# A decoder's expert mixture: when the owners of tiles are read, and which engine copies which weights

## The diff under test

Four things. The reads of eight owners were aligned so that those of all quarters fell on the same tiles (k = 0, 8, 16, ...); each quarter now has its own turn. ScalarE's copy of quarter 1's large down weight becomes a third DMA of SyncE, which reads its owners ahead of its wait. The up weights of tile 0 are copied before ScalarE and VectorE wait for the tile's rows. GpSimd clears the padding after two gathers instead of before the first.

```diff
--- before.py
+++ after.py
@@ -1970,7 +1970,7 @@
         fetched = [st.sem("ex_fetched%d" % i) for i in range(2)]
         s = {n: st.sem("ex_" + n) for n in (
             "padded",
-            "w_in", "c_in", "w_out", "c_out",
+            "w_in", "c_in", "c_out",
             "turned", "copied_low", "copied_high", "hidden", "gated", "acted", "downed", "ycopied",
             "weighted", "spread", "scaled", "added", "shifted", "applied")}
         came = [st.sem("co_came%d" % t) for t in range(NT)]
@@ -1979,15 +1979,15 @@
 
         block = stack.enter_context(nc.Block())
 
-        def owner_of(owners, engine, table, count, k, q):
+        def owner_of(owners, engine, table, count, k, q, turn=0):
 
             n = q * NTILE + k
-            at = n - n % 8
+            at = q * NTILE + min(NTILE - 8, max(0, k - (k + turn) % 8))
             if (table.name, at) not in owners:
                 owners[table.name, at] = nc.values_load_multi_w_load_instructions(
                     table[0:1, at:at + 8], engines=(engine,), min_val=0, max_val=count - 1,
                     skip_runtime_bounds_check_because="route takes the minimum with count - 1")[1]
-            return owners[table.name, at][n % 8]
+            return owners[table.name, at][n - at]
 
         def lagging(k, lag):
 
@@ -2002,12 +2002,12 @@
 
         @block.gpsimd
         def _(pool):
-            for n in range(2):
-                last = pool.memset(a[:, n, 0, :], 0.0)
-            last.then_inc(s["padded"], 1)
-
             pool.wait_ge(in_rows, 16)
             for k in range(NTILE + LAG):
+                if k == 2:
+                    for n in range(2):
+                        last = pool.memset(a[:, n, 0, :], 0.0)
+                    last.then_inc(s["padded"], 1)
                 if k < NTILE:
                     need(pool, s["turned"], 2 * (k - 3))
                     pool.indirect_dma_start(
@@ -2027,11 +2027,11 @@
             owners = {}
             sp.wait_ge(loads["w_out"], 16)
             for j in range(NTILE):
+                held = [owner_of(owners, mybir.EngineType.SP, tiles.owner, NE, j, q, 3 * (q - 1)) for q in (1, 2, 3)]
                 need(sp, s["downed"], j - 1)
-                for q in (2, 3):
-                    e = owner_of(owners, mybir.EngineType.SP, tiles.owner, NE, k=j, q=q)
-                    sp.dma_start(w_out[0:INTER, j % 2, q - 1, :],
-                                 W.w_out[0:INTER, bass.ds(e, 1), :].rearrange("p a n -> p (a n)")
+                for n in range(3):
+                    sp.dma_start(w_out[0:INTER, j % 2, n, :],
+                                 W.w_out[0:INTER, bass.ds(held[n], 1), :].rearrange("p a n -> p (a n)")
                                  ).then_inc(fetched[j % 2], 16)
             for v in range(4):
                 sp.wait_ge(scattered[v], 16 * (NTILE // 4))
@@ -2104,8 +2104,7 @@
                     if j == 0:
                         pe.wait_ge(loads["w_out"], 16)
                         pe.wait_ge(loads["c_out"], 16)
-                    pe.wait_ge(s["w_out"], j + 1)
-                    pe.wait_ge(fetched[j % 2], 32 * (j // 2 + 1))
+                    pe.wait_ge(fetched[j % 2], 48 * (j // 2 + 1))
                     for q in range(4):
                         mine = slice(q * Q, (q + 1) * Q)
                         w = (W.w_out[0:INTER, bass.ds(e, 1), :].rearrange("p a n -> p (a n)") if q == 0
@@ -2134,32 +2133,30 @@
 
         @block.scalar
         def _(act):
-            owners, held = {}, {}
+            owners = {}
             act.wait_ge(loads["w_in"], 16)
-            act.wait_ge(loads["w_out"], 16)
+
+            def fill(k):
+                need(act, s["hidden"], k - 1)
+                for q in (1, 2, 3):
+                    e = owner_of(owners, mybir.EngineType.Activation, tiles.owner, NE, k, q, 3 * (q - 1))
+                    nc.scalar.activation(w_in[:, k % 2, q - 1], W.w_in[:, bass.ds(e * KD, KD), :],
+                                         ACT.Copy).then_inc(s["w_in"], 1)
+
+            fill(0)
             for k in range(NTILE + 3):
                 act.wait_ge(s["turned"], 2 * k + 1)
                 need(act, s["hidden"], min(k - 1, NTILE))
                 need(act, s["downed"], k - 4)
                 nc.scalar.activation(*halves(k, 0), ACT.Copy).then_inc(s["copied_low"], 1)
-                if k < NTILE:
-                    held[k] = [owner_of(owners, mybir.EngineType.Activation, tiles.owner, NE, k, q)
-                               for q in (1, 2, 3)]
-                    for n in range(3):
-                        nc.scalar.activation(w_in[:, k % 2, n], W.w_in[:, bass.ds(held[k][n] * KD, KD), :],
-                                             ACT.Copy).then_inc(s["w_in"], 1)
+                if 0 < k < NTILE:
+                    fill(k)
                 j = lagging(k, 1)
                 if j is not None:
                     act.wait_ge(s["hidden"], j + 1)
                     need(act, s["acted"], j - 1)
                     nc.scalar.activation(sg[:, j % 2, :], psG[:, j % 2, INTER:2 * INTER + CINTER],
                                          ACT.Silu).then_inc(s["gated"], 1)
-                j = lagging(k, 2)
-                if j is not None:
-                    need(act, s["downed"], j - 1)
-                    nc.scalar.activation(w_out[0:INTER, j % 2, 0, :],
-                                         W.w_out[0:INTER, bass.ds(held.pop(j)[0], 1), :].rearrange("p a n -> p (a n)"),
-                                         ACT.Copy).then_inc(s["w_out"], 1)
                 j = lagging(k, 3)
                 if j is not None:
                     act.wait_ge(s["downed"], j + 1)
@@ -2181,23 +2178,30 @@
 
         @block.vector
         def _(dve):
-            dve.wait_ge(s["padded"], 1)
             owners, held = {}, {}
             dve.wait_ge(loads["c_in"], 16)
-            dve.wait_ge(loads["c_out"], 16)
+
+            def fill(k):
+                held[k] = []
+                need(dve, s["hidden"], k - 1)
+                for q in (1, 2, 3):
+                    held[k].append(owner_of(owners, mybir.EngineType.DVE, tiles.chunk, NC, k, q, 3 * (q - 1)))
+                    nc.vector.tensor_copy(c_in[:, k % 2, q - 1],
+                                          W.c_in[:, bass.ds(held[k][-1] * KD, KD), :]).then_inc(s["c_in"], 1)
+
+            fill(0)
             for k in range(NTILE + 3):
                 dve.wait_ge(s["turned"], 2 * k + 2)
                 need(dve, s["hidden"], min(k - 1, NTILE))
                 need(dve, s["downed"], k - 4)
                 nc.vector.tensor_copy(*halves(k, 1)).then_inc(s["copied_high"], 1)
-                if k < NTILE:
-                    held[k] = [owner_of(owners, mybir.EngineType.DVE, tiles.chunk, NC, k, q) for q in (1, 2, 3)]
-                    need(dve, s["hidden"], k - 1)
-                    for n in range(3):
-                        nc.vector.tensor_copy(c_in[:, k % 2, n],
-                                              W.c_in[:, bass.ds(held[k][n] * KD, KD), :]).then_inc(s["c_in"], 1)
+                if 0 < k < NTILE:
+                    fill(k)
                 j = lagging(k, 1)
                 if j is not None:
+                    if j == 0:
+                        dve.wait_ge(s["padded"], 1)
+                        dve.wait_ge(loads["c_out"], 16)
                     dve.wait_ge(s["gated"], j + 1)
                     nc.vector.tensor_tensor(a[:, j % 2, 0, 0:INTER], psG[:, j % 2, 0:INTER],
                                             sg[:, j % 2, 0:INTER], ALU.mult)
```

## The computation

```python
def _moe(x2d, Wg, Wu, Wd, cw):
    g = jnp.einsum('th,ehi->eti', x2d, Wg)
    u = jnp.einsum('th,ehi->eti', x2d, Wu)
    a = jax.nn.silu(g) * u * cw.T[:, :, None]
    return jnp.einsum('eti,eih->th', a, Wd)
...
    _, sel = jax.lax.top_k(scores, TOP_K)
...
large = _moe(x, Wg, Wu, Wd, cw_large)
small = _moe(x, cWg, cWu, cWd, cw_small)
return (large + SMALL_SCALE * small).reshape(B, S, H)
```

## Baseline

| | |
|---|---|
| time, median of 3 | 812.45 us (810.34 to 812.76) |
| the profiled execution's own time | 810.87 us |
| its span | 809.1 us |
| mean granted TensorE clock | 0.959 |
| mixture, first up weights to last down weights | 650.90 to 777.3 us |
| ScalarE's copy of a large down weight, L2160 | x40, mean 405 ns |
| VectorE's copies of small down weights, L2212 | x114 up to 775 us, mean 286 ns |
| fetches of large down weights, L2033 | x80, 96 KB each |

### Profiler output for the unedited kernel

How to read it: one execution, slowest core, us unless ns; L and a number is a source line. 1 busy time by engine, 2 the same in 40 slices (tenths; PEclk the granted TensorE clock), 3 DMA queues, 4 the chain that set the end, 5 groups by cost and what they waited for, 6 DMA issues and landing times. The chain is left out here.

```text
span 809.1 us, 19661 instructions
## 1 busy us (share of the span) xinstructions
PE 719.5 (89%) x6512; PEld 469.1 (58%) x6512; DVE 585.2 (72%) x2061; ACT 462.9 (57%) x1488; POOL 394.9 (49%) x344
## 2 busy tenths in 40 slices
PE   6999898998779999999999999998895689999944
PEld 3766666666665444455556555787674545555523
DVE  2756877697796777799999998342346567778756
ACT  2378777675422100399999997100334377888844
POOL 4445654564002566677777776000730146777620
PEclk9999999999998999999999999999996589999987
DMA  9600000000001667610000000430368524454445
GB/s 319 223 2 2 1 2 1 2 1 1 1 1 31 168 154 189 168 37 2 2 2 2 2 2 2 190 149 21 107 251 217 155 80 140 142 159 144 142 123 180
DMA packets 41202, 71.13 MB, mean 88 GB/s; under 512 B 7872, under 2 KB 30028, under 8 KB 40240
## 3 DMA queue, kind: packets, MB, share of 16 engines
q1 hardware_dynamic: 29664, 49.27, 19.3%
q0 software_dynamic: 4896, 11.95, 5.0%
q10 hardware_dynamic: 6544, 8.67, 4.0%
HBM read 41.01 MB, written 9.84 MB: 63 GB/s over the span
## 5 line engine op out<-in xcount | busy, mean ns | idle before, releaser
L1432 ACT ACTIVATE a_room<-a_room,a_nm 128x257 f32<-128x257 f32 x256 | 126.9, 499 | 74.3 <-DVE a_nm L1269 74.1
L1473 POOL TENSOR_TENSOR a_room<-a_room,a_rd 128x1024 f32<-128x1024 f32 x64 | 121.1, 1893 | 46.7 <-DVE a_rd L1277 46.7
L1269 DVE CUSTOM_DVE_ANT_0 a_room<-a_ps,table,NSK 128x256 f32<-128x256 f32 x256 | 111.2, 472 | 0.8 <-PE a_ps L1125 0.8
L838 ACT ACTIVATE l_Pr<-l_Sm,l_nm 128x128 f32<-128x128 f32 (+1 forms) x192 | 88.3, 461 | 32.9 <-DVE l_nm L658 18.9
L924 POOL TENSOR_TENSOR l_Pr<-l_Pr,l_rd 128x256 f32<-128x256 f32 (+1 forms) x80 | 81.9, 1041 | 46.8 <-DVE l_rd L672 46.6
L1125 PEld LDWEIGHTS a_ps<-room 64*128 64x128 f32 x512 | 44.1, 186 | 53.2 <-DVE a_nm L1269 45.6
L1125 PE MATMUL a_ps<-room 64*128 64x256 f32 x512 | 72.3, 402 | 0.6 <-DVE a_nm L1269 0.5
L1247 DVE SCALAR_TENSOR_TENSOR a_room<-a_ps,BQK,table 128x512 f32<-128x512 f32 x80 | 56.4, 746 | 19.1 <-PE a_ps L1206 19.1
L1206 PE MATMUL a_ps<-a_room,W 128*128 128x512 f32 x160 | 69.7, 593 | 0.0
L1153 PE MATMUL a_psO<-a_room,room 128*64 128x512 f32 x256 | 68.8, 617 | 0.0
L2020 POOL DMA_INDIRECT pairs<-ex_y,ti_index x40 | 47.0, 1174 | 31.7 <-ACT ex_y L2167 22.1
(11 more groups left out here) (332 smaller groups left out, 1729.2 us busy)
## 6 DMA issues: line engine op xcount, KB each, us to landing
CT<-room SPq DMA_DIRECT2D x80, 96.0 KB
room<-a_room SPq DMA_DIRECT2D x96, 64.0 KB, 2.1
room<-a_room ACTq DMA_DIRECT2D x96, 64.0 KB, 2.1
room<-in_w_in SPq DMA_DIRECT2D x1, 6144.0 KB, 18.2
room<-in_c_in SPq DMA_DIRECT2D x1, 4096.0 KB, 15.4
room<-pairs SPq DMA_DIRECT2D x8, 512.0 KB, 7.5
W<-in_w SPq DMA_DIRECT2D x1, 3072.0 KB, 12.4
room<-in_w_out SPq DMA_DIRECT2D x1, 3072.0 KB, 20.2
```

The source lines that it names most:

```text
L838: nc.scalar.activation(Pr[:, t % 4, n, 0:n_keys], Sm[:, t % 2, n, 0:n_keys], ACT.Exp, bias=nm[:, t % 2, n:n + 1], scale=-1.0, accum_out=de ...
L1269: nc.vector.tensor_tensor_reduce(out=Sm[:, t % 2, n, 0:S], in0=psS(t)[:, n // 2, n % 2, :], in1=c["window"][:, n % 2, :], scale=-1.0, scal ...
L1432: nc.scalar.activation(Pr[:, t % 4, n, :], Sm[:, t % 2, n, :], ACT.Exp, bias=nm[:, t % 2, n:n + 1], scale=-1.0, accum_out=den[:, t % 2, n: ...
L1473: pool.tensor_tensor(p, p, rd[:, t % 2, :].unsqueeze(2).to_broadcast([P, 4, S]), ALU.mult).then_inc(normed, 1)
```

## A guess before measuring

The prediction took TensorE to bound the kernel while the mixture's 40 tiles run. Its terms, -4.3 - 2.5 - 0.9 + 1.2 = -6.5 us, took 812.45 to about 806.0 us, range 802.5 to 810.0.

## Measured

The kernel now needs 0.92% more time.

The change makes the kernel slower: 819.58 us, median of 4 runs (819.32 to 820.29), against 811.99 us before; ratio 1.0092, 95% interval 1.0071 to 1.0112. The profiled execution took 819.32 us (span 817.4) against 810.87 (span 809.1).

A forecast was written before the change was run, and what follows sets the result against it.

The forecast's parts named there:

- What bounds the mixture: Over the mixture's 40 tiles TensorE bounds the kernel at 2.91 us per undisturbed tile; about 8.2 us of 121.69 are disturbance.
- The early first copies: At the start, owners read and weights copied ahead of tile 0's rows let its up multiplication begin near 648.4: 2.5 us gained.
- perhaps some of the low clock: At the mixture's start, earlier multiplication might also win back some of TensorE's time at the lower clock; no size given.
- One read at a time instead of three: At every eighth tile ScalarE reads one owner, not three in a row, and the read vanishes in slack: 4.3 us gained.
- SyncE's reads moved ahead of its wait: In SyncE's fetching of down weights, owner reads of 1.1 us move ahead of the wait: 0.9 us gained.
- A single read of about 0.6 us: On ScalarE in the mixture, one read of owners takes about 0.6 us and should vanish in the tile's slack.
- The third fetch, 1.2 us of stalls: In each tile SyncE's added issue of 0.67 us makes slow transfers stall TensorE, typical ones not: 1.2 us charged.
- The strongest way to the other side: If most transfers take 3.7 us, each tile pays about 0.2, 8.6 in all: 814 us; slower given 0.07.

## Afterwards

### Why the prediction was wrong

The forecast was 806.0 us (range 802.5 to 810.0), 6 us faster; measured were 819.58 us against 811.99, 7.6 us slower. The main cause is two costs of nearly equal size: SyncE's third fetch for each tile, 8.9 us (giving that weight back to ScalarE's copy, and nothing else, gave 810.69 us), and reads of eight owners that begin off a multiple of four words of their table, 7.4 us (laying the table out so that all begin at a multiple of eight gave 812.18). With both taken out the kernel took 803.44 us.

- **What bounds the mixture** (TensorE, 2.91 us for each undisturbed tile, everything above it disturbance): right, before and after.
- **The early first copies, 2.5 us gained**: right. Tile 0's up weights are multiplied at 648.46 us instead of 650.90. What the forecast left without a price, "perhaps some of the low clock", came too: from 651 to 655 us the granted clock was 0.50 before and 1.00 after.
- **One read at a time instead of three, 4.3 us gained from slack**: right in mechanism, but only where the reads stay short. In the kernel with both costs taken out, this, the early copies and SyncE's reads moved ahead of its wait gained 8.4 us (811.86 to 803.44) where 7.7 were forecast (4.3 + 2.5 + 0.9). By the traces its first three tiles took 8.0 us instead of 9.8, as the clock no longer fell, and the other 36 took 107.6 instead of 111.8: 4.2 us for the two kinds of reads, where 5.2 were forecast.
- **"A single read of about 0.6 us"**: this step failed. The forecast took the duration from the reads before without asking what in them would change. The change lets a block begin at any tile, so the eight owners of quarter 2 begin at words 85, 93, ... and those of quarter 3 at 122, 130, .... Such a read took 1.8 to 2.8 us. Eight of 17 were like this on each of three engines. ScalarE's and VectorE's idle time ahead of their copies doubled (9.2 us each to 18.2 and 19.1, with 4.1 of ScalarE's being a wait at the start). SyncE, though it reads ahead of its wait, came late: at five tiles its last fetch began 2.2 to 3.0 us after the down part that frees the buffer, against 2.0 at most where the reads were short. The same 17 reads at the same tiles from aligned blocks took 0.53 to 0.93 us. That it is where a block begins and not the tile was shown in the kernel before: with its table shifted by four, two and one words for three of the quarters, and every read at its old tile, the reads one or two words off took 1.7 to 2.5 us, and the kernel 842.16 us. The diff had it in plain view: `at = n - n % 8` became an expression with no such promise.
- **The third fetch, 1.2 us of stalls, or net 0.3 with the 0.9 us of reads moved away**: this step failed in size. Exchanging copy and fetch in kernels that already read ahead of the wait cost 8.7 and 8.9 us, where 1.2 were forecast; fetch and reads ahead together, put into the kernel before, cost 9.0 (820.85 us), where 0.3 were. The mechanism was right: the third issue lets the last fetch start 1.51 us after the down part that frees its buffer, instead of 0.84 (medians of tiles 2 to 36 after and before). A DMA of 1 KB in place of the third fetch, with the reads short and ScalarE's copy kept, alone cost 5.9 us (803.44 to 809.38). What was wrong was the claim that typical transfers fit.

  TensorE gets there 4.78 us after that down part if nothing holds it (forecast: 4.96), so with the wake-up of 0.24 a transfer may take 3.7 us with two fetches, and 3.0 with three. Counted from the last issue's start to its last semaphore update, transfers took 2.0 to 4.3 us before, a quarter of them over 3.4; with three fetches and short reads 2.1 to 4.4, a quarter over 3.3. The distribution hardly moved. The deadline moved into it. With three fetches and short reads the last landing came right ahead of the down part (within 0.35 us) at 13 of 35 tiles, before at 5 of 35. With both costs taken out 5 of 35 transfers took longer than 3.7 us, by 2.1 us in all; with the third fetch in, 14 of 35 took longer than 3.0, by 6.4 in all. The forecast judged transfers by one long one, 3.68 us, and by stalls that hadn't happened, rather than by their spread.
- **Where the fetch's cost falls**: comparing the two kernels with short reads, the 39 tiles take 5.1 us more with three fetches (120.8 against 115.6 us). Another 2.7 us come between the start of the last up weights and the end of the last down weights (9.5 against 6.8 us; in the kernel before that end is at 779.3 us, and the 777.3 in its table is tile 38's). Steps have no up part there and give a fetch less time: with two fetches TensorE gets to the last two down parts 3.9 and 3.1 us after the ones that free their buffers, not 4.78. This the forecast left out.
- **The strongest way to the other side** (most transfers at 3.7 us, 8.6 us, 814 us; with the forecast's own gains of 7.7 the sum is 813.4) named the right term, at a low chance of 0.07 for a slower kernel. That its size comes so near the 8.7 to 9.0 us of three pairs of kernels is luck: it took most transfers to last 3.7 us, and with three fetches and short reads their median was 2.7 and 3 of 35 were over 3.7. Of the slow reads it didn't know.

From the kernel before to the one after, step by step: -8.4 (early copies, spread reads and the rest) + 8.7 (third fetch) + 7.4 (slow reads) = +7.7 us, against +7.6. Such a walk adds up by itself; that the two costs don't depend on each other is shown by taking them out in either order: the fetch is worth 8.9 us with slow reads and 8.7 with short ones, the reads 7.4 with three fetches and 7.3 with two.

What the Trainium skill says on reads, "DMA: Bandwidth & Descriptors", section "Latency and other measured facts", is a floor for tensor_load of about 600 ns. The reads of aligned blocks here were near it, with the shortest below it: 0.52 us on SyncE, 0.54 on ScalarE and 0.59 on VectorE. The blocks off a multiple of four words took three to almost five times as long on the same engine.

Left open: what the chip does in a slow read (every read here is of eight words, so no run tells a cost per word from a cost per read), how a read fares that begins three words past a multiple of four (none does), and how much of the 2.8 us between the tiny and the full third fetch is traffic and how much the missing copy of ScalarE.

### What to carry to other kernels

When a change alters where an access begins, and not only when it happens, its old duration doesn't carry over: look whether an alignment that every measured instance had is lost. Spreading reads over tiles was a good idea: with the table padded so that blocks still begin at multiples of eight words, and with ScalarE keeping its copy, the kernel was 1.0% faster than the one before; with the padding alone it only drew level (812.18 us). And a transfer that is waited for must be judged by the tail of its landings against the deadline: 0.67 us more ahead of it, with the fetch that made them, cost 8.7 us over 40 tiles, as 14 of 35 transfers took longer than the 3.0 us then left, where only 5 had been longer than the 3.7 us left until then.

### What the hardware showed that was not expected

- A read of eight int32 words from SBUF into an engine's registers took 0.52 to 1.1 us where it began at a multiple of four words of its table, also where that was four words past a multiple of eight, and 1.7 to 2.8 us where it began one or two words past a multiple of four, on ScalarE, VectorE and SyncE alike.
- A DMA of 1 KB added to each tile cost 5.9 us over 40 tiles, two thirds of the 8.7 us that a fetch of 96 KB cost there when it took the place of ScalarE's copy.
